# A first map of two edge groups at once on TensorE's row halves, and the end of a state-space layer in one block

**Profile.** One profiled execution on the slowest core, in us unless ns is written; L12 is line 12 of the kernel. 1 busy time (PEld: TensorE's weight loads), 2 busy tenths in 40 slices (PEclk: granted clock), 3 DMA queues, 4 the chain that ended last, 5 costly groups with the idle time before them and its releaser, 6 DMA issues. The chain is left out here.

```text
span 5936.8 us, 66127 instructions
## 1 busy us (share of the span) xinstructions
PE 4201.6 (71%) x17570; PEld 2858.2 (48%) x17570; DVE 3418.7 (58%) x7226; ACT 2564.2 (43%) x5726; POOL 3079.4 (52%) x3064
## 2 busy tenths in 40 slices
PE   6799956566846998545548587768897593566766
PEld 3466644445744555212237344665444583333465
DVE  3344456656637777579943687336887315555443
ACT  4588833332323333355432454323332221777533
POOL 3377767762443777235520375335776222777434
PEclk9899977776978999679979699888998696777878
DMA  6333353345543444224440232563444452766357
GB/s 174 112 114 115 115 97 105 105 92 179 172 124 104 109 109 106 52 80 133 130 100 8 63 59 36 167 173 101 112 112 91 122 186 59 223 211 209 90 162 225
DMA packets 427919, 718.28 MB, mean 121 GB/s; under 512 B 150742, under 2 KB 306024, under 8 KB 421978
## 3 DMA queue, kind: packets, MB, share of 16 engines
q1 hardware_dynamic: 282031, 368.11, 21.5%
q0 software_dynamic: 142000, 341.11, 20.8%
q10 hardware_dynamic: 3530, 4.89, 0.2%
HBM read 572.87 MB, written 147.20 MB: 121 GB/s over the span
## 5 line engine op out<-in xcount | busy, mean ns | idle before, releaser
L584 PE MATMUL ps<-msg,same 128*125 128x256 f32 (+2 forms) x3328 | 1155.0, 487 | 484.5 <-DMA msg<-rel_rows,src_rel 226.3
L584 PEld LDWEIGHTS ps<-msg,same 128*125 128x125 f32 x3328 | 672.0, 227 | 992.7 <-DVE msg L706 270.8
L560 POOL DMA_INDIRECT msg<-d_gat,src_i x832 | 789.1, 948 | 273.6 <-issue 217.3
L482 POOL DMA_INDIRECT rec<-rec,slot_i x391 | 423.2, 1082 | 194.7 <-issue 118.7
L1615 ACT ACTIVATE hid<-ps_h,w 128x128 f32<-128x128 f32 (+1 forms) x700 | 270.1, 386 | 549.2 <-PE ps_h L1566 523.1
L560 POOL DMA_INDIRECT msg<-d_lin,src_i x416 | 394.2, 948 | 196.1 <-issue 97.2
L560 POOL DMA_INDIRECT msg<-rel_rows,src_rel x416 | 397.8, 956 | 142.7 <-issue 81.7
L1566 PE MATMUL ps_h<-xT,w 128*128 128x128 f32 (+1 forms) x2800 | 407.7, 300 | 47.2 <-issue 37.2
L645 ACT ACTIVATE same<-off 128x500 f32<-128x500 f32 x208 | 128.9, 620 | 675.6 <-PE ps L584 675.5
L1566 PEld LDWEIGHTS ps_h<-xT,w 128*128 128x128 f32 x2800 | 382.6, 196 | 76.4 <-issue 47.3
L639 ACT ACTIVATE off<-ramp_r,minus_lo 128x125 f32<-128x125 f32 x1248 | 390.6, 384 | 11.0 <-PEq L58 11.0
(11 more groups left out here) (605 smaller groups left out, 9172.1 us busy)
## 6 DMA issues: line engine op xcount, KB each, us to landing
w<-in_L_ffn_packed SPq DMA_DIRECT2D x170, 514.0 KB
fil<-rec SPq DMA_DIRECT2D x104, 512.0 KB
rows<-bc_d SPq DMA_DIRECT2D x96, 447.0 KB
w<-in_L_ffn_packed SPq DMA_DIRECT2D x16, 2052.0 KB
rel_rows<-row SPq DMA_DIRECT2D x25, 896.0 KB
got<-answered SPq DMA_DIRECT2D x30, 560.0 KB
lo_rows<-ffn_lo_r SPq DMA_DIRECT2D x32, 500.0 KB
msg<-d_gat,src_i POOLq DMA_INDIRECT x832
```

The lines of the kernel that those rows point to most:

```text
L482: nc.gpsimd.indirect_dma_start(k.rec, bass.IndirectOffsetOnAxis(slot_i[0:rows, c:c + 1], 0), rec[0:rows, g % R, j, :], None).then_inc(sent ...
L560: nc.gpsimd.indirect_dma_start(msg[:, g % R, j, :], None, table, bass.IndirectOffsetOnAxis(idx[:, n:n + 1], 0)).then_inc(msg_in[g % R], 16)
L584: nc.tensor.matmul(ps[:, j, 0:width], same[:, g % 2, j, :], msg[:, g % R, j, 0:width], start=True, stop=True).then_inc(mm, 1)
```

**Old kernel.**

- Time, median of 3 runs: 5943.34 us (5938.3 to 5944.97)
- The profiled execution: 5938.63 us; span 5936.8 us
- Busy over the span: PE 71%, DVE 58%, POOL 52%, PEld 48%, ACT 43%
- Records, first filter product to last scatter: 219 to 771 us of the span
- GpSimd scatters of the records (L482): 391, 423.2 us busy, a pause of 0.30 us before each
- End of the third layer: 3041 to 3307 us of the span

**Computes.**

```python
def ssp(x):
    return jax.nn.softplus(x) - LOG2
W = ssp(edge_attr @ mlp_w1 + mlp_b1) @ mlp_w2 + mlp_b2     # 50 -> 256 -> 256, one row an edge
```

```python
h_attn = _layer_norm(x + y[inv], ln_global_g, ln_global_b)
gate = jax.nn.sigmoid(h_local @ wl.T + h_attn @ wg.T)
h = gate * h_local + (1.0 - gate) * h_attn
ff = jax.nn.relu(h @ ff1_w.T + ff1_b) @ ff2_w.T + ff2_b     # 256 -> 512 -> 256
x = x + _layer_norm(h + ff, ln2_g, ln2_b)
```

**Change tried.** In make_records the attributes of an even group lie on partitions 0 to 49 and those of an odd group on 64 to 113, and w1 is there twice. TensorE does the first map of both groups of a pair together, as products at the row positions 0 and 64, alternating between the two. ScalarE makes only the abs; VectorE takes max(h, -b1) + ln(1 + exp(-|h + b1|)) from ps_h in PSUM, and the rest, (b1 - log 2) @ w2, is added to b2 once, ahead of the loop. The four banks of ps_h are one buffer of one pair: the first map of a pair waits until VectorE has finished both groups of the pair before, and ScalarE begins a pair when all four products of it are done.

The end of the third layer becomes one block, global_tail, in five groups of five tiles. TensorE does turn(g), turn_h(g-1), mix(g), up(g-1), down(g-1) in each round; the other engines follow in matching orders. Two sums move to GpSimd, the gate's product with one (ones_gate) is gone, ps_h of the feed-forward has two buffers in place of four.

The diff, cut to its core (left out are most of the new block's allocations and loads, and the bodies of removed functions, which stand above):

```diff
@@ -377,43 +377,49 @@
 def make_records(k, fld, slot_i, attr_t, m_w1, m_b1, m_w2, m_b2, noise):
     nc = k.nc
-    K1, GE = 50, G * 128
-    R = 3
+    K1, GE, UPPER = 50, G * 128, 64
+    R, RA = 3, 2
     with stage(k) as s:
-        attr = s.sb("attr", [K1, R, GE])
-        pos, hid = s.sb("pos", [128, 2, 2, GE]), s.sb("hid", [128, 2, 2, GE])
-        hs = s.sb("hs", [128, 2, 2, GE])
+        attr = s.sb("attr", [UPPER + K1, RA, GE])
+        hid, hs = s.sb("hid", [128, 2, 2, GE]), s.sb("hs", [128, 2, 2, GE])
+        minus_b1, floor = s.sb("minus_b1", [128, 2]), s.sb("floor", [128, 2, 128])
         rec = s.sb("rec", [128, R, G, RW])
-        w1, b1 = s.sb("w1", [K1, D]), s.sb("b1", [128, 2])
+        w1, b1 = s.sb("w1", [UPPER + K1, D]), s.sb("b1", [128, 2])
         w2, b2 = s.sb("w2", [128, 2, D]), s.sb("b2", [128, D])
         ps_h, ps_f = s.ps("ps_h", [128, 2, 2, 512]), s.ps("ps_f", [128, 2, G, D])
         w_in, hid_mm, hid_act, hid_exp, hid_ln, hs_done, fil_mm, rec_done = (
             s.sem(n) for n in ("w_in", "hid_mm", "hid_act", "hid_exp", "hid_ln", "hs_done", "fil_mm", "rec_done"))
-        attr_in, sent = ([s.sem(f"{n}{j}") for j in range(R)] for n in ("attr_in", "sent"))
-        noise_in = s.sem("noise_in")
+        attr_in, sent = [s.sem(f"attr_in{j}") for j in range(2 * RA)], [s.sem(f"sent{j}") for j in range(R)]
+        noise_in, floored, floor_mm, offset = (s.sem(n) for n in ("noise_in", "floored", "floor_mm", "offset"))
         with s.block() as block:
             @block.sync
             def _(sp):
                 with nc.allow_non_contiguous_dma(reason="one number a node"):
                     sp.dma_start(k.key[:], noise.rearrange("(t p) -> p t", p=P)).then_inc(noise_in, 16)
                 sp.wait_ge(noise_in, 16)
-                sp.dma_start(w1[:], m_w1).then_inc(w_in, 16)
+                sp.dma_start(w1[0:K1, :], m_w1).then_inc(w_in, 16)
+                sp.dma_start(w1[UPPER:UPPER + K1, :], m_w1).then_inc(w_in, 16)
                 sp.dma_start(b1[:], m_b1.rearrange("(c p) -> p c", p=128), allow_slow_non_contiguous=True).then_inc(w_in, 16)
                 sp.dma_start(w2[:], m_w2.rearrange("(c p) f -> p c f", p=128)).then_inc(w_in, 16)
                 sp.dma_start(b2[:], m_b2.partition_broadcast(128)).then_inc(w_in, 16)
                 for g in range(NGR):
-                    if g >= R:
-                        sp.wait_ge(hid_mm, 2 * (g - R) + 2)
-                    sp.dma_start(attr[:, g % R, :], attr_t[:, g * GE:(g + 1) * GE]).then_inc(attr_in[g % R], 16)
+                    pair, lane = g // 2, g % 2 * UPPER
+                    if pair >= RA:
+                        sp.wait_ge(hid_mm, 4 * (pair - RA) + 4)
+                    sp.dma_start(attr[lane:lane + K1, pair % RA, :], attr_t[:, g * GE:(g + 1) * GE]).then_inc(attr_in[g % (2 * RA)], 16)
             @block.tensor
             def _(pe):
-                def hidden(g):
-                    pe.wait_ge(attr_in[g % R], 16 * (g // R + 1))
-                    if g >= 2:
-                        pe.wait_ge(hid_act, g - 1)
+                def hidden(pair):
+                    for g in (2 * pair, 2 * pair + 1):
+                        pe.wait_ge(attr_in[g % (2 * RA)], 16 * (pair // RA + 1))
+                    if pair:
+                        pe.wait_ge(hs_done, 2 * pair)
                     for c in range(2):
-                        nc.tensor.matmul(ps_h[:, g % 2, c, :], w1[:, c * 128:(c + 1) * 128], attr[:, g % R, :], start=True, stop=True).then_inc(hid_mm, 1)
+                        for b in range(2):
+                            lane = b * UPPER
+                            nc.tensor.matmul(ps_h[:, b, c, :], w1[lane:lane + K1, c * 128:(c + 1) * 128], attr[lane:lane + K1, pair % RA, :], start=True, stop=True,
+                                             tile_position=(lane, 0)).then_inc(hid_mm, 1)
                 def filters(g):
                     pe.wait_ge(hs_done, g + 1)
@@ -425,25 +431,28 @@
                         if j % 2:
                             ins.then_inc(fil_mm, 1)
-                pe.wait_ge(w_in, 64)
+                pe.wait_ge(w_in, 80)
                 hidden(0)
-                hidden(1)
+                pe.wait_ge(floored, 2)
+                for c in range(2):
+                    ins = nc.tensor.matmul(ps_f[:, 0, 0, :], floor[:, c, :], w2[:, c, :], start=c == 0, stop=c == 1)
+                ins.then_inc(floor_mm, 1)
+                pe.wait_ge(offset, 1)
                 for g in range(NGR):
                     filters(g)
-                    if g + 2 < NGR:
-                        hidden(g + 2)
+                    if g % 2 == 0 and g + 2 < NGR:
+                        hidden(g // 2 + 1)
             @block.scalar
             def _(act):
                 nc.scalar.preload_act_table_set("natural_log_exp_and_others")
-                act.wait_ge(w_in, 64)
+                act.wait_ge(w_in, 80)
                 for g in range(NGR):
                     b = g % 2
                     if g >= 2:
                         act.wait_ge(hs_done, g - 1)
+                    act.wait_ge(hid_mm, 4 * (g // 2) + 4)
                     for c in range(2):
-                        act.wait_ge(hid_mm, 2 * g + c + 1)
-                        nc.scalar.activation(pos[:, b, c, :], ps_h[:, b, c, :], ACT.Relu, bias=b1[:, c:c + 1])
                         ins = nc.scalar.activation(hid[:, b, c, :], ps_h[:, b, c, :], ACT.Abs, bias=b1[:, c:c + 1])
                     ins.then_inc(hid_act, 1)
                     act.wait_ge(hid_act, g + 1)
@@ -453,13 +462,21 @@
             @block.vector
             def _(dve):
-                dve.wait_ge(w_in, 64)
+                dve.wait_ge(w_in, 80)
+                nc.vector.tensor_scalar(minus_b1[:], b1[:], -1.0, None, ALU.mult).then_inc(floored, 1)
+                nc.vector.tensor_scalar(floor[:], b1[:].unsqueeze(2).to_broadcast([128, 2, 128]), -math.log(2.0), None, ALU.add).then_inc(floored, 1)
+                dve.wait_ge(floor_mm, 1)
+                nc.vector.tensor_tensor(b2[:], ps_f[:, 0, 0, :], b2[:], ALU.add).then_inc(offset, 1)
+                dve.wait_ge(floored, 2)
+                dve.wait_ge(offset, 1)
                 def shifted(g):
                     dve.wait_ge(hid_ln, g + 1)
                     if g >= 2:
                         dve.wait_ge(fil_mm, 2 * (g - 1))
-                    nc.vector.scalar_tensor_tensor(hs[:, g % 2, :, :], hid[:, g % 2, :, :], -math.log(2.0), pos[:, g % 2, :, :], ALU.add, ALU.add).then_inc(hs_done, 1)
+                    for c in range(2):
+                        ins = nc.vector.scalar_tensor_tensor(hs[:, g % 2, c, :], ps_h[:, g % 2, c, :], minus_b1[:, c:c + 1], hid[:, g % 2, c, :], ALU.max, ALU.add)
+                    ins.then_inc(hs_done, 1)
                 shifted(0)
                 for g in range(NGR):
...
-def experts(k, cols, gate, acc, x):
...
-def turn_all(k, rows, cols):
...
-def global_branch(k, local, y, local_cols, y_cols, local_d, y_d, xn_d, gamma, beta):
+def global_tail(k, local_d, y_d, xn_d, gamma, beta, wl, wg, w1_d, b1_d, w2_d, b2_d, gamma2, beta2):
     nc = k.nc
...
+    STEP, F = 5, 512
+    GROUPS, FC = NT // STEP, 4
+    PARTS = ((0, 3 * P), (3 * P, 2 * P))
+    TURNS, TURNS_H = STEP, (STEP + 1) // 2
+    RELUS = FC * len(PARTS)
+    WEIGHTS = 5
+    span = lambda g: slice(g * STEP, (g + 1) * STEP)
+    at_turn = lambda g: g * (TURNS + TURNS_H) - (TURNS_H if g else 0)
+    at_turn_h = lambda g: at_turn(g + 1) + (TURNS if g + 1 < GROUPS else 0)
     with stage(k) as s:
...
             @block.sync
@@ -2392,90 +2270,212 @@
                 for g in range(GROUPS):
...
+            @block.gpsimd
+            def _(pool):
+                for g in range(GROUPS):
+                    pool.wait_ge(y_in[g], 32)
+                    pool.wait_ge(xn_in[g], 32)
+                    nc.gpsimd.tensor_tensor(y[:, span(g), :], y[:, span(g), :], xn[:, span(g), :], ALU.add).then_inc(summed, 1)
+                pool.wait_ge(loaded, 80)
+                for g in range(GROUPS):
+                    nc.gpsimd.tensor_tensor(k.x[:, span(g), :], k.x[:, span(g), :], wide(3), ALU.add).then_inc(raised, 1)
+                for g in range(GROUPS):
+                    pool.wait_ge(h_done, STEP * (g + 1))
+                    if g >= 2:
+                        pool.wait_ge(v_done, STEP * (g - 1))
+                    nc.gpsimd.tensor_tensor(base[:, g % 2, :, :], local[:, span(g), :], wide(4), ALU.add).then_inc(based, 1)
             @block.tensor
             def _(pe):
...
+                def turn(g):
                     pe.wait_ge(local_in[g], 32)
+                    pe.wait_ge(attn_done, g + 1)
                     for j in range(STEP):
...
+                        n, t = at_turn(g) + j, g * STEP + j
+                        room(n)
+                        for q, rows in enumerate((local, y)):
+                            for c in range(2):
```

(184 more changed lines are left out.)

132 lines of the change are left out of this document (19 added, 113 removed).

**Outcome.** New time over old: 0.9967, so close to no change.

| | before | changed |
|---|---|---|
| Time, median of 10 runs each | 5941.36 us | 5922.21 us (5915.67 to 5924.98) |
| Ratio, 95% interval | | 0.9967 (0.9958 to 0.9977) |
| Records, start of the first scatter to start of the last | 545.2 us | 524.6 us |
| End of the third layer, its first load to the next stage's first statistics | 266.0 us | 259.2 us |
| Span of the profiled execution | 5936.8 us | 5911.1 us |

The changed kernel is 19 us faster, against a forecast of 17 (5926 us, from the 5943.34 us of the first three runs of the kernel before). The two places share it otherwise than forecast: the records, forecast at about nothing, are 20.6 us shorter from scatter to scatter, and the end of the third layer, forecast 20 us shorter, is 6.8 us shorter.

The account below looks back on a forecast made before the run. TensorE was taken to pace the records, with a new loop closing after the change; about nothing from the records and 20 us less in the third layer's end went with a forecast of 5926 us, between 5892 and 5995.

Parts of the forecast that it names:

- Step 1: Records: TensorE paces them, 3.7 us of filter products and 2.0 us of first map, about 5.6 us a group.
- Step 2: Records: ps_h holds one pair only, so a new loop closes and not all of TensorE's saving is kept.
- Step 3: Records: the loop takes 10.9 to 11.4 us a pair against 11.1, from 10 us saved to 15 lost, about nothing.
- Step 4: Third layer's end: fused, it takes some 245 us in place of 266, 20 less, with four rounds of some 43 us.
- Step 5: Third layer's end, its start: about 43 us ahead of the four rounds.
- Step 6: Records: row halves don't run side by side, 12.9 us a pair, 85 us lost, kernel about 6010 us; no separate chance given.

**Why the forecast held in total and missed in its two terms.**

**What the change did.** The kernel got 19 us faster (5941.36 to 5922.21 us, ratio 0.9967, 0.9958 to 0.9977), and the main cause is the first map of two groups at once on TensorE's row halves, in a kernel whose soft-plus is read from PSUM. With the new records alone the kernel was 18 us faster than the one before (5937.16 to 5919.21 us, ratio 0.9971); with the fused block alone 8 us (5929.50 us, ratio 0.9988, 0.9978 to 0.9997). The two make 26 us and the whole change 19, a difference that lies within the intervals, each some 6 us to either side; beside the new records the block's share isn't resolved by the medians, and stands on the traces alone. In one run of the changed kernel with both groups of a pair on the same rows, one after the other, it took 5991.68 us, 69 us more than the changed kernel; with the soft-plus from PSUM and the old order it took 5939.30 us, the same as before (ratio 1.0004, 0.9994 to 1.0013). So taking relu from ScalarE gives nothing by itself: it is the shorter first map that gives, 1.99 us for eight instructions where they took 3.70 in series. Whether the row halves would give anything without the soft-plus from PSUM no run shows; by two estimates they would not. With relu, ScalarE has two more reads of a group in the loop of the single buffer, about 1.2 us on its 10.71, past the old 11.1 (before, four reads took 2.5 us; now two take 1.3). And with VectorE's old sum of two SBUF operands, every fourth scatter took 1.43 us in place of 0.97, so that GpSimd's eight scatters of a pair, with 0.30 us before each, took 11.1 us, the old pace; now they take 10.2.

**Step 1: TensorE paces the records before.** Right. In the old order with the soft-plus from PSUM, TensorE still had no gap and a group still took 5.57 us, while ScalarE waited 1.90 and GpSimd 0.77 us in each. The forecast didn't see that GpSimd was as full as TensorE before: it had only the 0.30 us pauses between its scatters.

**Step 2: the single buffer of a pair closes a loop.** Right. In the changed kernel TensorE waits 1.42 us a pair, and when the first map was made 1.7 us longer the pair grew from 10.71 to 12.39 us, though TensorE had a gap of 1.38 us left and alone would have needed less.

**Step 3: the loop takes 10.9 to 11.4 us, about what two groups took before, so the records give nothing.** This term was mis-sized. The loop takes 10.71 us. From ScalarE's start to the filters' start it is 4.93 us (3.5 of ScalarE, as forecast, and 1.4 of VectorE, forecast at 1.3), the filters 3.65, and from the start of the first map to ScalarE's next start 2.13. The products overlapped in full, so the 2.5 us that was allowed for a partial overlap was never needed, and the hand-overs took about 0.2 us where 0.4 was put. Over 49 pairs the 0.40 us saved a pair are 19.6 us, and the records did shrink by 20.6 (545.2 to 524.6 us). The lower end of the forecast's loop, with full overlap, saves 10 us; the upper, with a partial one, loses 15; it took about the middle. A loop within 4% of the old pace turns on tenths of a microsecond, and of its parts only the overlap could not be read from the trace before. The Trainium skill, page TensorE: Matmul & The Clock Gate, section Part 3: Packing small matmuls, says that matmuls whose operands lie in distinct row groups run concurrently; by that rule the full overlap was to be expected, and this trace agrees, for float32 in two instructions a product: eight in 1.99 us.

**Step 4: the fused end saves 20 us.** Mis-sized: 6.8 us, from 266.0 to 259.2. The four full rounds were put at 43 us each, 172 in all, and took 171.5; but this is a coincidence. One of them took 49.9 us and the others 40.5, 42.1 and 39.0, with a hold by ScalarE's norm of 5.8 us where 8 was put. The start, put at 43 us, took 49.5, and the last part, put at 30, took 38.1. In the last part the forecast left out the hold that it counted in every other round: from the start of the last transposes to the first product it was 8.0 us (3243.36 to 3251.37), products and norm took 29.2 (to 3280.5), near the 30 put, and 1.0 went by before the next stage. The round of 49.9 us was not foreseen at all: GpSimd's run of x + beta stands beside VectorE's sums and stretches four of them, from 0.42 to 2.98 us and from 1.49 to 4.06 and 4.17. With that sum on VectorE, in a wait for TensorE, the round took 39.3 us, the block 248.8 and the kernel 5905.77 us (ratio to before 0.9945, 0.9928 to 0.9961); on the same chip the kernel with the weights loaded later, whose block kept its 259.1 us, took 5917.40. This contention ate 10 us of the block's gain. The Trainium skill, GPSIMD Engine Reference, section 1. Specifications, says that GpSimd shares its SBUF interfaces with VectorE and contends with VectorE instructions with two SBUF inputs or in a 2-port mode; this trace agrees for most of the sums with two SBUF inputs beside the 18 us of GpSimd work, though one of 1280 columns took its usual 1.54 us there.

**Step 5: why the start took 49.5 us.** Partly open. In the changed kernel the second group's sum waits for its rows, which arrive behind 1.5 MB of weights. With the weights behind those rows the sum came 5.8 us sooner in the block, but ScalarE then waited 13.3 us for the weights, and the block took 259.1 us, unchanged. That wait is one of the program's order: ScalarE waits for all five weight loads ahead of its first copy, which uses none of them. So the run doesn't show that the order of the loads is worth nothing, and no run here has the late loads with that wait moved.

**Step 6: the strongest way to the other side, no overlap at about 6010 us.** It didn't come about. With both groups of a pair on the same rows the kernel took 5991.68 us. The size was put too high: the pair took 12.39 us where 12.9 was put, as eight serial instructions take 3.70 us and not 4.0, and the hand-overs 0.2 us less.

The total was right by luck: two misses of opposite sign, some 20 us too little in the records and 13 too much in the block, partly cancel, and of its own sum of 20 us the forecast took only 17, without working out the 3. The traces' sum of both, 27.4 us, is larger than the difference of the medians: the profiled execution of the changed kernel is one of its quicker ones (5912.8 us against a median of 5922.2).

**What to carry to other kernels.**

Where a product contracts over so few rows that two fit beside each other (here 50, at partitions 0 and 64) and TensorE has no gap, put a second batch on the other half of the rows: here that nearly halved the products' time (3.70 to 1.99 us), and the stage gained until the next loop closed. When a buffer is made single for it, write down the loop from buffer to buffer with each duration from the trace and compare it with the old pace; here 0.4 us a pair was the whole gain. Where one engine has no gap, look whether another is as full: here GpSimd was. Before work is moved to GpSimd because it is idle, look at what VectorE does beside it: a sum that would cost VectorE 7.4 us (five of 1.48) in its waits cost the kernel some 10 us on GpSimd.

**What the runs showed of the hardware that was not expected.**

GpSimd's own work stretches too. In the kernel before, every fourth scatter of the records takes longer, beside VectorE's sum of two SBUF operands:

```profile
403.78 1.23 DVE L462 SCALAR_TENSOR_TENSOR hs<-hid,pos 128x1024 f32<-128x1024 f32 x1 [3.07 <-ACT hid L452]
...
404.42 1.43 POOL L482 DMA_INDIRECT rec<-rec,slot_i  x1 [0.30 <-issue]
```

With one operand from PSUM, in the changed kernel and in the old order with soft-plus from PSUM, all of them take 0.97 us (at most 0.98; these kernels also make VectorE's sum in two instructions and not one). This is the line of the scatters among the costliest groups of instructions of that second kernel (busy us, mean ns, idle before and what ended it); the kernel before has 423.2 us and a mean of 1082 ns:

```profile
L495 POOL DMA_INDIRECT rec<-rec,slot_i x391 | 379.2, 970 | 241.7 <-DVE rec L486 151.7 <-issue 90.0
```

Giving this time back gained nothing by itself (ratio 1.0004), since TensorE paced the records at 5.56 us a group; but it had filled GpSimd to the same 5.56 us, so a faster TensorE alone might have met it. No run here has the row halves with the old sum in SBUF.
